# Second buffers filled by a transfer and a ScalarE copy, block 0 normalised on VectorE, and the first maxima spread over four PSUM banks

**Profiler page.** The page is one execution under the profiler, slowest core; times in us unless marked ns, Lnnn a source line. Parts: engine busy times, 40 slices in busy tenths (PEclk is TensorE's granted clock), DMA queues, the critical chain, the costliest instruction groups (busy, mean ns, idle before and its releaser), DMA issues.

```text
span 756.8 us, 21746 instructions
## 1 busy us (share of the span) xinstructions
PE 706.9 (93%) x8499; PEld 472.2 (62%) x8499; DVE 585.8 (77%) x1741; ACT 362.4 (48%) x739; POOL 306.4 (40%) x327
## 2 busy tenths in 40 slices
PE   4597999999999999999778999999999999999997
PEld 2365666666666666666555666666666666666664
DVE  6776788888888888888577878887777888777632
ACT  2165566767776676667562332333333233333321
POOL 6410221222211222122215656566666656664543
PEclk9589899999999999999999999999999999999999
DMA  2125123333323222333118366654445666544550
GB/s 59 58 87 148 62 85 102 102 102 102 101 61 101 86 70 93 102 102 101 59 35 207 73 138 154 155 134 113 118 122 137 152 155 120 131 103 108 119 139 29
DMA packets 64837, 79.96 MB, mean 106 GB/s; under 512 B 10960, under 2 KB 38880, under 8 KB 64736
## 3 DMA queue, kind: packets, MB, share of 16 engines
q1 hardware_dynamic: 64736, 78.58, 39.9%
HBM read 61.00 MB, written 17.56 MB: 104 GB/s over the span
## 4 chain that ended last, share of the span: by engine, by line
PE 80%; DVE 7%; DMA 5%; ACT 4%; issue 2%; SPq 1%; POOL 1%; DVEq 0%; ACTq 0%; PEldq 0%
PE ps_c L1571 14%; PE ps_att L1356 7%; PE ps_sc L1330 6%; PE ps_max L1288 5%; PE ps_max L1560 4%; PE ps_max L1562 4%; PE ps_max L1561 4%; PE ps_sc L1306 4%; PE ps_sc L1561 4%; PE ps_sc L1562 4%; PE ps_sc L1560 4%; PE ps_a L1254 3%; ACT probs L683 3%; PE ps_c L1574 2%; PE ps_b L1247 2%
## 5 line engine op out<-in xcount | busy, mean ns | idle before, releaser
L618 POOL TENSOR_TENSOR probs<-probs,stacks 128x512 f32<-128x512 f32 x128 | 165.0, 1290 | 125.7 <-DVE probs L1105 75.4
L775 ACT ACTIVATE probs<-ps_max 128x512 f32<-128x512 f32 x144 | 86.2, 598 | 220.1 <-PE ps_max L1562 216.5
L886 DVE TENSOR_REDUCE chunkmax<-ps_max 128x16 f32<-128x512 f32 (+1 forms) x256 | 155.3, 648 | 37.9 <-PE ps_max L1269 37.8
L683 ACT ACTIVATE probs<-ps_sc 128x512 f32<-128x512 f32 x256 | 138.9, 595 | 48.6 <-PE ps_sc L1306 47.6
L1105 DVE TENSOR_TENSOR probs<-probs,ps_sc 128x512 f32<-128x512 f32 x128 | 87.3, 682 | 69.6 <-PE ps_sc L1562 26.4
L1571 PE MATMUL ps_c<-probs,wd 128*128 128x512 f32 x256 | 130.3, 592 | 1.3 <-POOL probs L618 1.3
L1560 PE MATMUL ps_max<-xh,whigh 128*128 128x512 f32 x144 | 93.7, 650 | 2.9 <-DVE probs L1105 2.1
L531 POOL TENSOR_TENSOR xres<-xin,cvec 128x512 f32<-128x512 f32 x16 | 20.6, 1287 | 141.1 <-DVE x L938 140.7
L1330 PE MATMUL ps_sc<-stacks 32*64 32x192 f16 (+2 forms) x2048 | 64.4, 232 | 9.5 <-ACT probs L683 2.7
L1356 PE MATMUL ps_att<-probs,stacks 128*32 128x192 f32 (+1 forms) x1536 | 70.2, 317 | 0.0
L1288 PE MATMUL ps_max<-hl,qdiag 32*128 32x160 f16 (+4 forms) x1024 | 50.9, 220 | 16.0 <-DVE chunkmax L886 9.7
(11 more groups left out here) (164 smaller groups left out, 1257.1 us busy)
## 6 DMA issues: line engine op xcount, KB each, us to landing
stacks<-weight_scratch SPq DMA_DIRECT2D x32, 1024.0 KB, 10.0
stacks<-qk_scratch SPq DMA_DIRECT2D x48, 256.0 KB, 3.4
qk_scratch<-hl SPq DMA_DIRECT2D x32, 256.0 KB, 3.4
xin<-in_L_attn_x_dram SPq DMA_DIRECT2D x16, 256.0 KB, 3.1
x_scratch<-x SPq DMA_DIRECT2D x16, 256.0 KB, 2.2
xin<-x_scratch SPq DMA_DIRECT2D x16, 256.0 KB, 8.9
xres<-x_scratch SPq DMA_DIRECT2D x16, 256.0 KB, 8.9
out_dram<-result SPq DMA_DIRECT2D x16, 256.0 KB, 8.8
```

Of the source, the lines that this page charges most:

```text
L618: nc.gpsimd.tensor_tensor(inter[p % 3], gated[p % 2], spread[d % 2][:, p, :], ALU.mult).then_inc(inter_ready, 1)
L683: nc.scalar.activation(dst[:, :], ps_sc[s][:, 0:dst.shape[1]], ACT.Exp, scale=SCALE).then_inc(probs_ready, 1)
L775: nc.scalar.activation(silu[n % 2][rows, :], ps_max[n % 2][rows, :], ACT.Silu).then_inc(silu_ready, 1)
L886: nc.vector.tensor_reduce(chunkmax[:, 2 * pair + m, at:at + CHUNKS[h]], ps_max[m][:, 0:BANK_COLS[h]].rearrange("p (n k) -> p n k", k=KB), ...
```

**Timings so far.**

| what | value |
|---|---|
| median of three runs | 761.34 us (759.34 to 766.67) |
| the profiled execution: its time, its span | 758.62 us, 756.8 us |
| busy share of the span: PE, DVE, ACT, POOL | 93%, 77%, 48%, 40% |
| the chain that ended last: PE, DVE, DMA, ACT | 80%, 7%, 5%, 4% |
| mean granted TensorE clock | 0.972 |

**Computes.**

```python
x = x + attn(layernorm(x), w_in, b_in, w_out, b_out)
x = x + ffn(layernorm(x), gate_w, e_bias, gate_proj, up_proj, down_proj, sh_gate, sh_up, sh_down)

# attn: 16 heads of 8, window of 128 keys back
q, k, v = split(x @ w_in.T + b_in, 3)              # each to [b, h, s, 8]
scores = einsum('bhqd,bhkd->bhqk', q, k) / sqrt(8)
scores = where((j <= i) & (j >= i - 128), scores, -1e9)
out = einsum('bhqk,bhkd->bhqd', softmax(scores), v) @ w_out.T + b_out

# ffn: the 4 best of 16 experts (2 of 4 groups first), weights by sigmoid, scaled by 2.5
y = sum over chosen e of weight[e] * (silu(x @ gate_proj[e].T) * (x @ up_proj[e].T)) @ down_proj[e].T
return y + (silu(x @ sh_gate.T) * (x @ sh_up.T)) @ sh_down.T
```

**Modification.** GpSimd no longer fills buffer 1. Three of its four rows in each group of `qkstack[1]` are overwritten by each load, so SyncE copies only the fourth row from `qkstack[0]` by a transfer, and ScalarE copies the whole of `vdiag[0]` into `vdiag[1]`. For block 0, GpSimd computes only the inverse deviation, and VectorE applies mean and deviation, after it has filled `qkstack[0]` and before it fills `vdiag[0]`. The maxima of units 1, 3 and 5 of block 0 are written to `ps_sc`, which the scores of block 0 use later. GpSimd's constants are reordered.

```diff
--- before.py
+++ after.py
@@ -205,7 +205,9 @@
         rows_ready = sem("rows_ready")
         consts_ready = sem("consts_ready")
         ffn_consts_ready = sem("ffn_consts_ready")
-        cleared = [sem(f"cleared{p}") for p in range(2)]
+        cleared = sem("cleared")
+        stacks_copied = sem("stacks_copied")
+        rstd_ready = sem("rstd_ready")
         wt_done = sem("wt_done")
         wt_ready = sem("wt_ready")
         bv_ready = sem("bv_ready")
@@ -316,6 +318,12 @@
                 return xl[what[1]][:, :]
             return wrt[:, 1, :]
+        FIRST_MAXIMA = (1, 3, 5)
+
+        def max_banks(d, u):
+
+            return ps_sc if d == 0 and u in FIRST_MAXIMA else ps_max
+
         def after(engine, semaphore, value):
             if value > 0:
@@ -350,6 +358,12 @@
                 sp.dma_start(wds_raw[:, :], sh_down).then_inc(ffn_loaded, 16)
                 sp.dma_start(bias[:, :], e_bias.partition_broadcast(P)).then_inc(ffn_loaded, 16)
+            def copy_stacks():
+
+                sp.wait_ge(buffers_ready[0], 1)
+                sp.dma_start(qkstack[1][3:P:4, :, :, :].rearrange("q n g t -> q (n g t)"),
+                             qkstack[0][3:P:4, :, :, :].rearrange("q n g t -> q (n g t)")).then_inc(stacks_copied, 16)
+
             def store_split(d):
                 if not valid(d):
@@ -366,7 +380,10 @@
                 if not valid(d):
                     return
                 p = d % 2
-                sp.wait_ge(buffers_ready[p], 1)
+                if p == 1:
+                    sp.wait_ge(stacks_copied, 16)
+                else:
+                    sp.wait_ge(buffers_ready[0], 1)
                 sp.wait_ge(split_stored[p], 32 * (d // 2 + 1))
                 src = hl_d[p].rearrange("x (q g) t -> q x (g t)", g=G)
                 for t, parts in enumerate(PARTS):
@@ -446,11 +463,15 @@
                 sp.dma_start(out_t[d], result[d % 2][:, :, :]).then_inc(stored[d % 2], 16)
             for i in BODIES:
+                if i == 0:
+                    copy_stacks()
                 load_max(i - 1, 1)
                 store_x1(i - 2)
                 load_x(i + 1)
                 store_split(i)
                 load_stacks(i)
+                if i == 0:
+                    sp.wait_ge(stacks_copied, 16)
                 load_max(i, 0)
                 if i == 1:
                     load_ffn_weights()
@@ -532,7 +553,10 @@
                                         cvec[:, :].unsqueeze(1).to_broadcast([P, NT, E]), ALU.add
                                         ).then_inc(xres_ready, 1)
-            layer_norm(0)
+            inverse_deviation(0)
+            pool.wait_ge(pool_chain, 2)
+            pool.sem_inc(rstd_ready, 1)
+            pool.sem_inc(pool_chain, 1)
             nc.gpsimd.memset(repeat[:, :], 0.0).then_inc(const_ready, 1)
             pool.wait_ge(const_ready, made())
             nc.gpsimd.memset(edges[:, :, :], 0.0).then_inc(const_ready, 1)
@@ -550,17 +574,6 @@
             pool.sem_inc(consts_ready, 1)
             pool.wait_ge(cvec_ready, 1)
-            def clear():
-
-                nc.gpsimd.memset(qkstack[1][:, 1, :, :], MAX_UNIT)
-                nc.gpsimd.memset(qkstack[1][:, 0, :, :], 0.0)
-                nc.gpsimd.memset(vdiag[1][:, :, :], 0.0).then_inc(cleared[1], 1)
-                for e in range(2):
-                    pool.wait_ge(cleared[1], e + 1)
-                    nc.gpsimd.memset(vdiag[1][TB * e:TB * e + TB, :, 16 * e + HD], 1.0).then_inc(cleared[1], 1)
-                pool.wait_ge(cleared[1], 3)
-                pool.sem_inc(buffers_ready[1], 1)
-
             def other_constants():
                 nc.gpsimd.memset(repeat2[:, :, :], 0.0).then_inc(const_ready, 1)
@@ -577,6 +590,9 @@
                     select(edges2[rows, 1, :], ALU.is_ge, 0, [[-1, TB]], MASKED, 1).then_inc(const_ready, 1)
                     pool.wait_ge(const_ready, made())
                 pool.sem_inc(consts2_ready, 1)
+
+            def ffn_constants():
+
                 nc.gpsimd.memset(masked0[:, :, :], FILLER).then_inc(const_ready, 1)
                 pool.wait_ge(const_ready, made())
                 nc.gpsimd.memset(needles[:, :, :], FILLER).then_inc(const_ready, 1)
@@ -590,10 +606,10 @@
             for i in range(STEPS):
                 residual(i)
                 if i == 0:
-                    clear()
+                    other_constants()
                 layer_norm(i + 1)
                 if i == 0:
-                    other_constants()
+                    ffn_constants()
             layer_norm(STEPS + 1)
@@ -712,6 +728,12 @@
             act.wait_ge(bqk_done, 1)
             nc.scalar.copy(bqk[:, :], ps_c[:, P:P + 2]).then_inc(bqk_ready, 1)
+            def copy_vdiag():
+
+                act.wait_ge(buffers_ready[0], 1)
+                nc.scalar.copy(vdiag[1][:, :, :], vdiag[0][:, :, :]).then_inc(buffers_ready[1], 1)
+                act.wait_ge(buffers_ready[1], 1)
+
             def body(i):
                 now, prep = i - 1, i
                 exps(now, 0)
@@ -722,6 +744,8 @@
                 high_part(prep, 1)
                 exps(now, 3)
                 exps(now, 4)
+                if i == 0:
+                    copy_vdiag()
                 spread_v(prep)
                 exps(now, 5)
                 take_att(now, 0)
@@ -884,7 +908,7 @@
                 for m in range(2):
                     dve.wait_ge(max_full, 16 * d + 2 * u + m + 1)
                     nc.vector.tensor_reduce(chunkmax[:, 2 * pair + m, at:at + CHUNKS[h]],
-                                            ps_max[m][:, 0:BANK_COLS[h]].rearrange("p (n k) -> p n k", k=KB),
+                                            max_banks(d, u)[m][:, 0:BANK_COLS[h]].rearrange("p (n k) -> p n k", k=KB),
                                             AX.X, ALU.max).then_inc(max_free, 1)
             def row_maxima(d, b):
@@ -939,15 +963,26 @@
                                         ps_c[:, 2 * P:4 * P].rearrange("p (t e) -> p t e", t=2),
                                         xres[p][:, 2 * b:2 * b + 2, :], ALU.add).then_inc(x1_ready, 1)
-            def clear():
+            def clear_stacks():
                 nc.vector.memset(qkstack[0][:, 1, :, :], MAX_UNIT)
                 nc.vector.memset(qkstack[0][:, 0, :, :], 0.0)
-                nc.vector.memset(vdiag[0][:, :, :], 0.0).then_inc(cleared[0], 1)
-                dve.wait_ge(cleared[0], 1)
+
+            def clear_values():
+
+                nc.vector.memset(vdiag[0][:, :, :], 0.0).then_inc(cleared, 1)
+                dve.wait_ge(cleared, 1)
                 for e in range(2):
                     last = nc.vector.memset(vdiag[0][TB * e:TB * e + TB, :, 16 * e + HD], 1.0)
                 last.then_inc(buffers_ready[0], 1)
+
+            def first_normalise():
+
+                dve.wait_ge(rstd_ready, 1)
+                for t in range(NT):
+                    last = nc.vector.tensor_scalar(xhat[:, t, :], xin[0][:, t, :], meanvar[:, t, 0:1], rstd[:, t:t + 1],
+                                                   ALU.subtract, ALU.mult)
+                last.then_inc(xhat_ready, 1)
             def body(i):
                 now, prep = i - 1, i
@@ -1164,7 +1199,9 @@
                     stage(1)
             statistics(0)
-            clear()
+            clear_stacks()
+            first_normalise()
+            clear_values()
             dve.wait_ge(ident_ready, 1)
             nc.vector.tensor_reduce(headrow[:, :], ident[:, :].rearrange("p (k c) -> p c k", c=C), AX.X, ALU.add
                                     ).then_inc(rows_ready, 1)
@@ -1278,14 +1315,18 @@
                 if u == 0:
                     pe.wait_ge(qdiag_ready, d + 1)
                     pe.wait_ge(high_ready, 2 * d + 2)
-                after(pe, max_free, 16 * d + 2 * u)
+                if d > 0 or u == 7:
+                    pe.wait_ge(max_free, 16 * d + 2 * u)
+                else:
+                    after(pe, max_free, 2 * (u - 1))
+                banks = max_banks(d, u)
                 windows = []
                 for k, n in enumerate(KEY_BANKS[h]):
                     _, at, key0, width = KEYWIN[n]
                     for m in range(2):
                         g = 2 * pair + m
                         rows = slice(32 * g, 32 * g + 32)
-                        mm(ps_max[m][:, at:at + width], qdiag[rows, b * NB + n, :, :].rearrange("p c k -> p (c k)"),
+                        mm(banks[m][:, at:at + width], qdiag[rows, b * NB + n, :, :].rearrange("p c k -> p (c k)"),
                            hl[rows, 0, 1, b * S + key0:b * S + key0 + width],
                            start=(k == 0), stop=False, skip_group_check=True, tile_position=(32 * g, 0))
                     if width == WIN and windows and windows[-1][3]:
@@ -1295,7 +1336,7 @@
                 for w, window in enumerate(windows):
                     for m in range(2):
                         g = 2 * pair + m
```

(4 more changed lines are left out.)

**Outcome.** The edit saved 0.72% of the run time.

| what | before | after |
|---|---|---|
| median of 20 runs each | 763.32 us (758.19 to 766.67) | 757.42 us (752.98 to 761.63) |
| ratio, 95% interval | | 0.9928 (0.9909 to 0.9948) |
| the profiled executions: time, span | 758.62 us, 756.8 us | 755.73 us, 754.0 us |
| mean granted TensorE clock of the profile | 0.972 | 0.974 |
| first scores start (profile) | 35.30 us | 28.65 us |

What follows compares the result with a forecast made beforehand. It took block 0's single-thread start-up, mostly VectorE's spreading, to bound the first 35 us, then TensorE. Minus 5.3, minus 1.6 and plus 0.4 made minus 6.5 us; 0.8 from the clock gave 754.0 us, range 749.0 to 759.5.

Steps and rivals of the forecast that it cites:

- The sum at the first scores: Start-up of block 0, ahead of TensorE's chain: all terms together bring the first scores 6.5 us earlier.
- The spreading: VectorE's four instructions spreading block 0's q into qdiag: from 7.08 to 1.8 us without GpSimd's clears, minus 5.3 us.
- How the clears hold VectorE: During block 0's spreading: VectorE seems to get a turn only between two of GpSimd's clears, 1.95 us each.
- Normalising on VectorE: Layer norm of block 0: subtraction and product move to VectorE behind its clear of the stack, xhat some 0.4 us later.
- What starts the first maxima: Start-up chain of block 0: the first maxima follow VectorE's spreading of q into qdiag; no size of its own.
- The first maxima in two pairs of PSUM banks instead of one: Ahead of block 0's first row maxima: VectorE's wait of 0.78 us falls away twice, minus 1.6 us.
- The transfers behind the maxima: Trip of block 0's maxima through a scratch tensor before the first scores: stays, 2.14 us for the first.
- The copies that fill the second buffers: Start-up: ScalarE's 128x2048 copy lies in its wait for the maxima, the stack's transfer ends before its reader; no cost.
- The other outcome that was named: Whole kernel: shifted start changes clock dips, or copies hold up ScalarE and the queue; gain lost and more, about 765 us.
- The clock: Behind the first scores: granted TensorE clock perhaps rises a little earlier, worth up to 3 us, 0.8 us taken.
- From the first scores to the end: Stage behind the first scores, TensorE busy without a gap at granted clock 0.61: it shifts as a whole.

Runs made afterwards that it cites:

- the run in which that product came later: Changed kernel with GpSimd's clears put back as 19 small pieces, GpSimd waiting on its own semaphore behind each: 756.67 us, ratio 0.9876 (0.9828 to 0.9924).

**Why the prediction was right, and which of its steps were not.**

The time was forecast at 754.0 us with a range of 749.0 to 759.5, and 757.42 us was measured, a ratio of 0.9928 (0.9909 to 0.9948), about 5.5 us less (4.0 to 6.9). The forecast was 7.3 us below the 761.34 us known then, so the gain was smaller than forecast; the kernel before also came out at 763.32 us in the 20 runs. The main cause is GpSimd's clears of the second buffers: they held up VectorE's spreading of q, which all first maxima wait for. With only the clears put back, into tiles that nothing reads for long, spreading took 6.07 us instead of 1.28, the first scores came at 32.92 instead of 28.65 us, and the ratio to the kernel before was 1.0012 (0.9978 to 1.0045). The transfer and the copy that fill the second buffers stayed in that run, so they did not make the gain.

- **The sum at the first scores, forecast as 6.5 us earlier.** It was 6.65 us (35.30 to 28.65 us). That the sum fits so closely is in part luck: spreading gave 0.5 us more than forecast and the transfers 0.4 us, and a term that was missing took 0.6 us back.
- **The spreading, forecast to fall from 7.08 to 1.8 us.** It fell to 1.28 us. GpSimd's small constants were a milder neighbour than assumed. Each has a wait of GpSimd on its own semaphore behind it. With clears put back as pieces of 128x256 and such a wait behind each, spreading took 1.54 us, so this lets VectorE in.
- **How the clears hold VectorE, forecast as one turn between two clears.** In the kernel before there had been such turns (1.41 us and then up to 1.97 us each), but as a rule for clears the step failed. With the three clears put back into other tiles one spreading instruction was held for 5.29 us, over all three. With the clears cut into 19 pieces back to back, one was held for 5.23 us, over all of them; with a wait behind each piece the longest of the four took 0.48 us. Why a turn passes in the kernel before and not in these runs is open. It is not that VectorE was there before the clears began: before, its first instruction started together with GpSimd's residual addition ahead of the clears, at 13.93 us, but with the 19 pieces it also started while that addition ran (13.87 us, the addition until 14.15 us). The tiles that were cleared differ too, and neither they nor the time since the addition's start were varied alone.
- **Normalising on VectorE, forecast at 0.4 us later.** The first transposes start at 9.29 instead of 8.78 us, 0.51 later. With the layer norm back on GpSimd they started at 8.63 us, and yet the first scores did not move (28.66 us): the spreading then ran into GpSimd's residual addition and took 2.39 us, the row maxima were stored 0.27 us later, and their transfers happened to be 0.26 us shorter.
- **What starts the first maxima, taken to be the spreading.** After the change it ended at 15.72 us, and TensorE started them at 16.59 us, behind ScalarE's high part of k (15.75 us, 0.69 us). Little was lost by that, since VectorE then had its two low parts to do before the first chunk maxima in any case.
- **The first maxima in two pairs of PSUM banks instead of one, forecast at 1.6 us.** The stretch from the first chunk maxima to the first row maxima fell from 7.67 to 5.94 us, 1.73 less. With one pair of banks put back it took 7.45 us, 1.51 more. The first scores then came 1.68 us later, but half of that was a slower store of the maxima (2.55 instead of 1.69 us), and the ratio to the kernel before was 0.9971 (0.9945 to 0.9996).
- **The transfers behind the maxima, forecast to stay.** They took 3.85 instead of 4.27 us. That is no gift of the change: the same store of 8 KB took 1.69 us here, 2.16 us in the kernel before, and 1.43 to 2.55 us over two of the other runs. Ahead of them a term was missing: one small tensor-scalar instruction of 128x32 took 0.78 instead of 0.23 us, while GpSimd's product of block 1 ran (23.30 to 24.34 us).
- **The copies that fill the second buffers, forecast to cost nothing.** ScalarE's copy took 1.89 us from 16.34 us on. Its next work, the copy of v, started at 18.26 us, where it had started at 22.72 us before, and it waited 3.56 us for the first scores ahead of its first exponentials. The transfer was issued at 11.83 us, 4.6 us ahead of SyncE's next one. The other outcome that was named, about 765 us because the copies hold things up or the clock dips more, did not come.
- **The clock, forecast to give another 0.8 us.** It gave nothing there. Score matmuls ran at their fast length (0.41 instead of 0.64 us for twelve) from 43.04 us before and from 36.72 us after, which is 7.74 and 8.07 us behind the first scores. The low stretch moved with the work.
- **From the first scores to the end, forecast as a shift of the whole.** The lead of 6.65 us and the 5.5 us of the ratio (4.0 to 6.9) agree within the measurement. In the one pair of profiles only 2.8 us were left, and most of the loss has a place. From 82.97 to 106.54 us of the changed kernel the lead fell from 7.6 to 5.1 us. Within that lies a stretch at clock 0.57, at 94 to 98 us, where the kernel before had 1.00. Just ahead of it TensorE had stood idle for 1.12 us behind VectorE's maxima, and VectorE for 1.19 us behind a load of x. Another 1.5 us went at 144 us, where one store of 8 KB of row maxima took 3.45 us against 1.44 us in the kernel before, and TensorE waited 1.45 us for the load behind it. Whether such late transfers are chance or come from the shift was not tested; the 20 runs of the changed kernel spread over 8.65 us.

The page "SBUF — State Buffer" of the Trainium skill, section "Who interferes with whom", says that `tensor_scalar` can enter a mode with two ports that GpSimd shares, and that `tensor_tensor` meets GpSimd's reads but not its writes. The runs agree: beside the same write-only clears, the tensor-scalar form was held for 5.29 us and the product of two tensors took 0.68 us each, unheld. The section also says that whoever issues first keeps the ports "for the whole instruction". That fits the kernel before, where a hold was about as long as one clear (1.97 against 1.95 us). In two other runs the hold lasted over several GpSimd instructions back to back, over 19 of them for 5.23 us against 0.26 us for one, and there the measurement decides.

**What to carry to other kernels.**

When a VectorE instruction takes several times its usual length, look at what GpSimd does in that very stretch before looking at VectorE's own work. Here 4.3 us of start-up came from clears of a buffer that is only needed one block later. They need not be removed: with the clears put back, a semaphore wait between their pieces, or VectorE's spreading as a product of two tensors, gave a gain as well (ratios of 0.9876 and 0.9887, the changed kernel itself did not run beside them). The gain lay ahead of the stage in which TensorE is busy almost without gaps, and there it can be read from how far the first instruction of that stage moves: 6.65 us here, and 5.5 us (4.0 to 6.9) in the time. One pair of profiles is too few for the time itself; theirs differ by 2.8 us.

A small change ahead of a transfer also moves instructions of two engines onto each other or apart. In the changed kernel a VectorE instruction of 128x32 took 0.78 instead of 0.23 us beside GpSimd's product, and the run in which that product came later got 0.6 us back. So when a step is tested by one edit, compare stretch by stretch, and not only where the chain ends.

**What the runs showed of the hardware.**

- GpSimd's clears of 128x2048 took 1.80 us each when one VectorE instruction stood still through them or was of the form that was not held, and 1.95 us in the kernel before (into another tile), where VectorE got its turns. The exchange may cost GpSimd 0.15 us a turn; the tile differs too.
- A gap of GpSimd as short as a wait on its own semaphore was enough for VectorE's spreading to get in: pieces of 128x256 followed each other after 0.26 us back to back and after 0.37 us with the wait, and the longest of the four spreading instructions took 5.23 and 0.48 us.
- From the store of 8 KB of row maxima to the load behind it 1.4 us passed for most blocks, but 1.7, 2.2 and 2.6 us ahead of the first scores in three kernels, and 3.45 us once in the changed kernel.
- The granted clock of the first windows does not fit the matmuls in them. At 9.29 us it stands at 1.00, but four transposes took 1.12 us at 9.29 us, as they did at clock 0.50 later (1.11 us at 24.39 us), against 0.66 us at full clock (in the kernel before, at 54.15 us).
- After the change the first maxima fall into a short stretch at full clock (eight matmuls in 0.40 us at 16.59 us), where the kernel before did nothing on TensorE (no busy time from 16.0 to 18.5 us, then 0.61 us for the eight at 21.11 us). The clock then fell in both, between 18 and 18.5 us before and between 19 and 19.5 us after, although TensorE had had more to do after the change (1.34 us busy of 16.0 to 18.5 us instead of none).
